# Transposes of the key tiles' shares moved ahead of the last part's scores, in a graph attention layer

**Profiler page.** The page is one execution under the profiler, slowest core; times in us unless marked ns, Lnnn a source line. Parts: engine busy times, 40 slices in busy tenths (PEclk is TensorE's granted clock), DMA queues, the critical chain, the costliest instruction groups (busy, mean ns, idle before and its releaser), DMA issues. The chain is left out here.

```text
span 2280.3 us, 50408 instructions
## 1 busy us (share of the span) xinstructions
PE 2244.7 (98%) x19968; PEld 1766.3 (77%) x19968; DVE 1863.3 (82%) x3776; ACT 1923.8 (84%) x2724; POOL 1009.8 (44%) x592
## 2 busy tenths in 40 slices
PE   8999999999999999999999999999999999899997
PEld 4688888888888888888888888888888888667665
DVE  4788888988888888888888988888898888645544
ACT  4499999999999999999999999999999999822221
POOL 6175555555555555555555555555555551000000
PEclk9999999999999999999999999999999999999999
DMA  9632222222222222276222222222222220301110
GB/s 310 225 116 83 86 83 85 78 83 82 80 86 84 82 82 87 78 181 171 87 87 87 87 87 87 87 84 88 82 80 84 82 82 27 98 21 53 56 38 19
DMA packets 152279, 208.80 MB, mean 92 GB/s; under 512 B 16880, under 2 KB 77296, under 8 KB 151280
## 3 DMA queue, kind: packets, MB, share of 16 engines
q1 hardware_dynamic: 151120, 201.39, 29.7%
q0 software_dynamic: 928, 4.19, 0.5%
HBM read 178.26 MB, written 23.07 MB: 88 GB/s over the span
## 5 line engine op out<-in xcount | busy, mean ns | idle before, releaser
L118 POOL TENSOR_SCALAR mask<-adj_part 128x512 bf16<-128x512 int32 x504 | 967.5, 1925 | 877.9 <-DMA adj_part<-in_adj 679.9
L784 DVE CUSTOM_DVE_ANT_0 exps<-score_ps,mask 128x1024 f32<-128x1024 f32 x1024 | 1220.8, 1220 | 39.9 <-PE score_ps L643 26.9
L757 ACT ACTIVATE exps<-exps,neg_max 128x2048 f32<-128x2048 f32 x512 | 1020.4, 1997 | 3.3 <-DVE neg_max L795 3.3
L679 PEld LDWEIGHTS turn_ps<-ident,exps 128*128 128x128 f32 x8192 | 917.5, 140 | 54.4 <-ACT exps L757 2.3
L679 PE MATMUL turn_ps<-ident,exps 128*128 128x128 f32 x8192 | 956.8, 272 | 2.8 <-ACT turned_sb L745 2.5
L745 ACT ACTIVATE turned_sb<-turn_ps 128x512 f32<-128x512 f32 x1536 | 830.8, 597 | 77.5 <-PE turn_ps L679 65.9
L643 PE MATMUL score_ps<-k_stack,q_stack 128*128 128x512 f32 x2048 | 611.1, 420 | 1.5 <-DVE part_max L784 1.5
L695 PE MATMUL turn_ps<-turned_sb,v_sb 128*32 128x256 f32 x8192 | 468.6, 381 | 0.0
L643 PEld LDWEIGHTS score_ps<-k_stack,q_stack 128*128 128x128 f32 x2048 | 336.7, 189 | 117.0 <-issue 53.4
L695 PEld LDWEIGHTS turn_ps<-turned_sb,v_sb 128*32 128x32 f32 x8192 | 253.1, 110 | 175.3 <-issue 21.1
L807 DVE COPY turned_sb<-turn_ps 128x512 f32<-128x512 f32 x512 | 351.2, 686 | 7.5 <-PE turn_ps L679 7.5
(11 more groups left out here) (57 smaller groups left out, 666.8 us busy)
## 6 DMA issues: line engine op xcount, KB each, us to landing
adj_part<-in_adj SPq DMA_DIRECT2D x496, 256.0 KB, 2.8
q_stack<-q_halves SPq DMA_DIRECT2D x256, 64.0 KB, 2.3
q_halves<-turned_sb SPq DMA_DIRECT2D x16, 512.0 KB, 4.7
k_stack<-k_halves SPq DMA_DIRECT2D x16, 512.0 KB, 8.5
exps<-in_x_T SPq DMA_DIRECT2D x8, 512.0 KB, 11.7
k_stack<-exps SPq DMA_DIRECT2D x32, 128.0 KB, 6.2
k_halves<-turned_sb SPq DMA_DIRECT2D x8, 512.0 KB, 5.3
ctx_rows<-ctx_rows_sb SPq DMA_DIRECT2D x64, 64.0 KB, 2.5
```

The costliest lines, as they stand in the source:

```text
L118: nc.gpsimd.tensor_scalar(mask[buf][:, c * CONV:(c + 1) * CONV], adj_part[c % 2][:, :], 0.0, MASKED, ALU.is_equal, ALU.mult).then_inc(adj_ ...
L679: last = nc.tensor.transpose(bank_of(v, FILLS * k + f)[:, j * P:(j + 1) * P], part[:, kt * P:(kt + 1) * P], ident[:, :])
L757: nc.scalar.activation(exps[s][:, cols], exps[s][:, cols], ACT.Exp, bias=neg_max[:, b, s:s + 1], scale=1.0, accum_out=half_sums[:, b, half ...
L784: nc.vector.tensor_tensor_reduce(out=exps[s][:, part_of(u, k)], in0=score_ps[s][:, :], in1=mask[u // GROUP % 2 * PAIRED + s][:, k * WIDE:( ...
```

**Timings so far.**

| what | value |
|---|---|
| time, median of three (lowest to highest) | 2281.05 us (2280.06 to 2284.98) |
| the profiled execution, its time and its span | 2282.16 us, 2280.3 us |
| TensorE busy (matmuls; weight loads) | 2244.7 us, 98% of the span; 1766.3 us, 77% |
| ScalarE (ACT) busy | 1923.8 us, 84% |
| VectorE (DVE) busy | 1863.3 us, 82% |
| GpSimd (POOL) busy | 1009.8 us, 44% |
| mean granted TensorE clock | 0.996 |
| one step, from the scores that open it at 1401.50 us to those of the next at 1416.25 us | 14.75 us |

**Reference program.**

```python
mask = adj.astype(jnp.float32) + jnp.eye(n, dtype=jnp.float32)
q = (h @ Wq.T + bq).reshape(n, N_HEADS, D_K)      # k and v alike; n = 4096, D_K = 32
...
scores = jnp.einsum('nhd,mhd->hnm', q, k) / jnp.sqrt(jnp.float32(D_K))
scores = jnp.where(mask[None, :, :] == 0, jnp.float32(-1000000000.0), scores)
attn = jax.nn.softmax(scores, axis=-1)
ctx = jnp.einsum('hnm,mhd->nhd', attn, v).reshape(n, D_MODEL)
```

**Change tried.** The transposes of the shares (`turn_sums`) move within a step of TensorE, from after the next unit's first scores to between fill (2, 0) and the scores of part 3. They so take place 9 of the 18 fills of a step instead of place 16, later fills take a bank one further on, and the waits for banks are worked out from the new places. On VectorE `add_tiles` goes from the start of the step after to the place behind the copy of part 1 in the same step.

```diff
--- before.py
+++ after.py
@@ -139,7 +139,7 @@
 
 
             TURN_BANKS = 4
-            SUMS_FILL, WEIGHED_FILL, FILLS_OF_STEP = 16, 17, 18
+            SUMS_FILL, WEIGHED_FILL, FILLS_OF_STEP = 9, 17, 18
 
             BY_DVE = 2
             BY_ACT = (0, 1, 3)
@@ -193,6 +193,11 @@
 
             def fill_number(v, k, f):
                 return FILLS * (PARTS * v + k) + f
+
+            def place_of(k, f):
+
+                n = FILLS * k + f
+                return n if n < SUMS_FILL else n + 1
 
             def bank_of(v, n):
 
@@ -653,17 +658,18 @@
 
                         pe.wait_ge(drained, ITEMS - TURN_BANKS + (ITEMS + n) % TURN_BANKS + 1)
                         return
-                    if before >= 0 or before + FILLS_OF_STEP < SUMS_FILL:
-                        u = v if before >= 0 else v - 1
-                        k, f = divmod(before % FILLS_OF_STEP, FILLS)
-                        if there(u) and f == BY_DVE:
+                    u, place = (v, before) if before >= 0 else (v - 1, before + FILLS_OF_STEP)
+                    if place == SUMS_FILL:
+                        if u > 0:
+                            pe.wait_ge(summed, u)
+                    elif place == WEIGHED_FILL:
+                        pe.wait_ge(ctx_copied, u + 1)
+                    elif there(u):
+                        k, f = divmod(place if place < SUMS_FILL else place - 1, FILLS)
+                        if f == BY_DVE:
                             pe.wait_ge(dve_copied, dve_copies_of(u, k))
-                        elif there(u):
+                        else:
                             pe.wait_ge(act_copied, act_copies_of(u, k, f))
-                    elif before + FILLS_OF_STEP == SUMS_FILL and v > 1:
-                        pe.wait_ge(summed, v - 1)
-                    elif before + FILLS_OF_STEP == WEIGHED_FILL and v > 0:
-                        pe.wait_ge(ctx_copied, v)
 
                 def turn(v, k, *fills):
                     if not there(v):
@@ -672,11 +678,11 @@
                         c, s = f // PAIRED, f % PAIRED
                         if k % 2 == 0 and c == 0:
                             pe.wait_ge(exped, exps_of(v, k // 2, s))
-                        wait_for_bank(v, FILLS * k + f)
+                        wait_for_bank(v, place_of(k, f))
                         part = exps[s][:, part_of(v, k)]
                         for j in range(SUB):
                             kt = c * SUB + j
-                            last = nc.tensor.transpose(bank_of(v, FILLS * k + f)[:, j * P:(j + 1) * P],
+                            last = nc.tensor.transpose(bank_of(v, place_of(k, f))[:, j * P:(j + 1) * P],
                                                        part[:, kt * P:(kt + 1) * P], ident[:, :])
                         last.then_inc(turned, 1)
 
@@ -721,13 +727,13 @@
                     score(v + 1, 2, 1)
                     turn(v, 1, 1, 2, 3)
                     turn(v, 2, 0)
+                    turn_sums(v)
                     score(v + 1, 3, 0)
                     score(v + 1, 3, 1)
                     turn(v, 2, 1, 2, 3)
                     turn(v, 3, 0, 1, 2, 3)
                     score(v + 2, 0, 0)
                     score(v + 2, 0, 1)
-                    turn_sums(v)
                     weigh(v)
 
             @block.scalar
@@ -743,7 +749,7 @@
                         if v == 0:
                             wait_for_stores(act, c)
                         nc.scalar.activation(turned_sb[c][:, :, s, :],
-                                             bank_of(v, FILLS * k + f)[:, :].rearrange("p (j n) -> p j n", j=SUB),
+                                             bank_of(v, place_of(k, f))[:, :].rearrange("p (j n) -> p j n", j=SUB),
                                              ACT.Copy).then_inc(act_copied, 1)
 
                 def exponent(u, half, s):
@@ -805,7 +811,7 @@
                     if v == 0:
                         wait_for_stores(dve, c)
                     nc.vector.tensor_copy(turned_sb[c][:, :, s, :],
-                                          bank_of(v, FILLS * k + BY_DVE)[:, :].rearrange(
+                                          bank_of(v, place_of(k, BY_DVE))[:, :].rearrange(
                                               "p (j n) -> p j n", j=SUB)).then_inc(dve_copied, 1)
 
                 def add_sums(v):
@@ -854,7 +860,6 @@
                 front_vector(dve, mask_scores, find_max)
                 for v in range(UNITS + 2):
                     mask_scores(v + 1, 0, 1)
-                    add_tiles(v - 2)
                     normalize(v - 2)
                     add_sums(v - 1)
                     copy_ctx(v - 1)
@@ -865,6 +870,7 @@
                     mask_scores(v + 1, 2, 0)
                     mask_scores(v + 1, 2, 1)
                     copy(v, 1)
+                    add_tiles(v - 1)
                     mask_scores(v + 1, 3, 0)
                     copy(v, 2)
                     mask_scores(v + 1, 3, 1)
```

**Predicted.** The prediction took TensorE and ScalarE to bound the 14.75 us step together; a longer loop through ScalarE's copy (1, 1) adds about 1.1 us a step, 140 us over 127 steps, giving 2421 us, between 2395 and 2435.

**After the run.** Slower: a run takes 3.9% more time than it did.

The changed kernel takes 2371.87 us (median, 2370.24 to 2373.73) against 2282.98 us before (the median of four executions, where the table above has three): a ratio of 1.039, 95% interval 1.0378 to 1.0403. It is 88.9 us slower. The direction was forecast, but 2421 us was not, and 2371.87 lies under the stated range.

The account below looks back on a forecast made before the run.

Parts of the forecast that it names:

- What bound the step: In the attention, TensorE and ScalarE together bound the 14.75 us step; ScalarE waits only 0.28 and 0.17 us for transposes.
- The wait: At place 9 TensorE, ready at 1407.27 us, stands still some 0.8 us until ScalarE's copy (1, 1) ends near 1408.03.
- The term for what follows the wait: After copy (1, 1), 0.05 us signal, 0.37 sums and 0.76 scores bring fill (2, 1) to 1409.22 instead of 1408.14.
- with no idle time to give back, so the delay returns in every step: ScalarE's work behind copy (3, 3), through the next copy (1, 1), has no slack: about 1.1 us a step, 140 over 127.
- The other side: ScalarE leads enough to finish copy (1, 1) before TensorE arrives; only 0.23 us saved 127 times, 2252 us; faster: chance 0.02.
- the wait of 0.23 us for VectorE's mask: TensorE's wait for the mask vanishes inside the new wait for copy (1, 1).
- VectorE's sum: add_tiles, earlier on VectorE, stays hidden: the mask and copy behind it come 0.3 us or more ahead of their users.

**Why the direction was right and the size wrong.**

**The cause.** The change makes the kernel 88.9 us slower, because the transposes of the context's shares (below: the sums) at their new place need the PSUM bank of fill (1, 1), the second fill of part 1, and ScalarE copies that fill (copy (1, 1)) only after a 2 us exponential. TensorE stands still for 0.81 us there in each step (103.1 us over the run), and the two score passes, which used to run while ScalarE made that copy, and the sums now follow it. The loop from that copy to the same copy one step later becomes 15.47 us, where the step was 14.75. Added up along TensorE's loads, the step is 0.84 us longer at the wait, 0.17 for the sums and 0.01 for the transposes behind them, and shorter by 0.07 in the score passes and 0.23 ahead of the weighing of the values, where the sums stood: the whole 0.72. Putting nothing but the wait into the old kernel made it 2378.07 us, slower than the change; cutting the exponential ahead of the copy to a quarter of its columns, with the rest left out, brought the changed kernel from 2371.87 to 2275.92 us, and the old one only to 2279.79.

**What bound the step: nearly right.** The forecast had TensorE and ScalarE bind the old step together. With the last exponential cut to a quarter the old kernel gained only 3 us, so ScalarE did not bind it; but its loop ran only some 0.1 us under the 14.75, so that nearly all of a delay in it counts.

**The wait: right.** The forecast had TensorE ready when the copy had yet to begin, standing still for some 0.8 us. It measured 0.81.

**The term for what follows the wait: too large by 0.15 us.** About 0.05 us of signal, 0.37 of sums and 0.76 of scores were to bring the next transposes 1.08 us later. From copy (1, 1) to copy (3, 3) it became 0.93 us longer. The sums cost 0.17 us from their first load to the scores' first, not 0.37. The 0.37 us were those of loads right behind scores, and with the sums put behind both score passes of part 3 they took 0.37 again; after a wait their two loads took 0.20. From the scores' first load to the next transposes it took 0.80, not 0.76. Over 127 steps the difference is 19 us.

**The failed step: "with no idle time to give back, so the delay returns in every step".** The forecast let the whole delay return because ScalarE's part of the loop, from copy (3, 3) to the next copy (1, 1), was taken to be without waits and so fixed. It shrank from 10.56 to 10.34 us, 28 us over 127 steps. Among the four copies that open a unit, the third came 0.18 us late, waiting for TensorE by the order of the work, and the timeline had drawn them as one group. The move itself took that wait away: without the sums ahead of the weighing, TensorE pauses 0.36 us there where sums and pause took 0.58 (from the scores' last load at 1412.08 to 1412.66 before), and reaches the next unit's fills sooner. With nothing but the wait put into the old kernel the sums stay there, the four copies still take 2.24 us rather than 2.04, and the step is 15.50 us. So 0.93 less 0.22 is 0.71 us a step, 90 us in all; the forecast had 1.1 and 140. The same holds throughout: the three traced kernels with the sums ahead of the weighing show 2.23 or 2.24 us for these copies, the four with them moved show 2.04.

**The other side: named, and too hopeful.** Without the wait the forecast saw 2252 us. With the exponential cut, the changed kernel took 2275.92, 4 us under the old one with the same cut. The forecast counted the wait of 0.23 us for VectorE's mask at its full length. The two score passes took 0.87 us with it, from their first load to the next transposes, and 0.80 in the changed kernel without it, so it had cost 0.07. With the exponential cut, a new pause of 0.22 us stood ahead of the next transposes, whose bank is now that of fill (1, 2), copied by VectorE until 0.12 us before they start; the 28 transposes behind it took 3.01 us instead of 3.17, so that it cost little too. A pause of the loads is not yet a delay of that length.

**VectorE's sum: hidden, as forecast, but by little.** In the changed kernel no transpose waits for it: the copy behind it ends at 1409.37, some 0.3 us ahead of its user (an estimate, 20 of the 28 loads in from 1407.38). With the sums' transposes put behind both score passes of part 3, VectorE waited 0.44 us for them, and TensorE waited 0.31 us for a copy behind the sum. That kernel took 2320.19 us; of the 0.33 us by which its step is longer than the old one, 0.18 lie in the transposes with that gap.

**What to carry to other kernels.**

When an item moves in a fixed round of buffers, work out for its new place whose copy frees its buffer and what that engine does just before. Count everything that the waiting engine has behind the wait as part of the loop; only what stands ahead of the wait is hidden. Close the loop engine by engine, with the waits inside groups that the timeline draws as one, since a move that lengthens one side of a loop can shorten the other. Price a wait from start to start of the work around it, and not by the length of the gap. If the wait can't go, put the work that doesn't depend on it ahead: one score pass of 0.3 us of loads moved ahead took the loop from 15.47 to 15.00 us here.

The Trainium skill, Perfetto Trace Analysis, section Optimization Strategy, says that the same gap, repeated on the engine that should be full, can mean that there is not enough SBUF or PSUM. The trace agrees in kind: the 0.81 us gap comes back 127 times and is a wait for one of four PSUM banks. The order of their use matters here: with the same four banks and the sums' transposes behind both score passes, the gap is gone and the kernel takes 2320.19 us instead of 2371.87. More banks were not tried.

**What the runs showed of the hardware.**

TensorE's weight loads pause where the tiles change shape. From the scores' 128x128 loads to the 128x32 loads of the weighing it is 0.36 us in the four kernels where the scores come just before, and back it is 0.41 us in all seven. In the changed kernel the row names ScalarE's copy for the 0.36, but the copy that the weighing's bank needs, of fill (3, 0), stands in the group of three that ended at 1410.70, and the weighing's first load came at 1411.68; with the short exponential the pause is 0.36 us as well. Two transposes put ahead of the weighing take the time to 0.54 us, so that they cost only about 0.2 beyond the pause. That the change of shape makes the pauses is read from where they stand; no kernel here was run without it. The Trainium skill, TensorEngine Tiling (Array Packing), section Key Properties, has it that a change of the tiling mode drains TensorE; the two pauses fit that, with 0.77 us a step beside them.
